# Layer 0's attention: another order of the transfers on the queue, inversion of the sums inside a period, scaling one group behind

### What is the reference?

```python
score = jnp.einsum('bhqd,bhkd->bhqk', q, k) / jnp.sqrt(jnp.float32(HEAD_DIM))
weights = jax.nn.softmax(score, axis=-1)
attn = jnp.einsum('bhqk,bhkd->bhqd', weights, v)
attn = attn.transpose(0, 2, 1, 3).reshape(B, S, EMB)
return _linear(attn, Wo, bo)
```

### Which lines change?

The loop over the groups on the DMA queue is written anew. The second half's maxima are stored, then comes the wait for the finished group, the stacks for the group after next, the gathering of the finished group's sums, the load of the second half's maxima, the store of the inverted sums, the first half of the next group. VectorE inverts the sums of group r - 2 after the tile k = 12 of period r, where it inverted those of r - 3 before the first tile. GpSimd scales group r - 2 in round r instead of r - 4, and splits the output weights in round 0. After the loop one group is left to scale instead of three.

```diff
-    CONSTANTS_AT = 9
+    CONSTANTS_AT, INVERT_AT = 9, 12
@@ the DMA queue
+                store_max(0, 0)
+                load_max(0, 0)
                 for r in range(NR):
-                    store_max(r, 0)
-                    load_max(r, 0)
-                    if r >= 2:
-                        sp.wait_ge(avs_done, r)
-                        gather_sums(sp, g, r - 2)
-                    if r >= 3:
-                        store_inverse(r - 3)
                     store_max(r, 1)
+                    if r >= 1:
+                        sp.wait_ge(avs_done, r + 1)
+                        if r + 2 < NR:
+                            load_stacks(sp, g, r + 2)
+                        gather_sums(sp, g, r - 1)
                     load_max(r, 1)
-                    if r >= 3:
-                        load_inverse(r - 3)
-                    if r >= 1 and r + 2 < NR:
-                        sp.wait_ge(avs_done, r + 1)
-                        load_stacks(sp, g, r + 2)
-                sp.wait_ge(avs_done, NR)
-                gather_sums(sp, g, NR - 2)
-                for r in range(NR - 3, NR - 1):
-                    store_inverse(r)
-                    load_inverse(r)
+                    if r >= 1:
+                        store_inverse(r - 1)
+                    if r + 1 < NR:
+                        store_max(r + 1, 0)
+                    if r >= 1:
+                        load_inverse(r - 1)
+                    if r + 1 < NR:
+                        load_max(r + 1, 0)
@@ GpSimd
+                    if r == 0:
+                        split_on_pool(pool, o.w_raw, o.w_hi, o.w_lo, o.loaded, o.split_done, 48)
                     if r == 2:
-                        split_on_pool(pool, o.w_raw, o.w_hi, o.w_lo, o.loaded, o.split_done, 48)
-                    if r >= 4:
                         for i, count in enumerate(g.all_stores):
                             pool.wait_ge(g.parts_stored[i], count)
-                        normalise(r - 4)
-                for r in range(NR - 4, NR - 1):
-                    normalise(r)
+                    if r >= 2:
+                        normalise(r - 2)
+                normalise(NR - 2)
@@ VectorE
                 for r in range(NR):
-                    if r >= 3:
-                        invert(r - 3)
                     for k in range(AU):
                         tile_max(r, k)
                         if k == 2 and r >= 1:
                             turn_max(r - 1, 1)
+                        if k == INVERT_AT and r >= 2:
+                            invert(r - 2)
                         if k == 18:
                             turn_max(r, 0)
                 turn_max(NR - 1, 1)
                 constants.start(dve)
-                invert(NR - 3)
                 constants.round_rhs(dve)
                 invert(NR - 2)
```

### What does the profiler show before the change?

How to read it: one execution, slowest core, us unless ns; L and a number is a source line. 1 busy time by engine, 2 the same in 40 slices (tenths; PEclk the granted TensorE clock), 3 DMA queues, 4 the chain that set the end, 5 groups by cost and what they waited for, 6 DMA issues and landing times. The chain is left out here.

```text
span 1503.0 us, 24542 instructions
## 1 busy us (share of the span) xinstructions
PE 1389.0 (92%) x8330; PEld 1127.9 (75%) x8330; DVE 879.6 (59%) x1696; ACT 681.5 (45%) x1106; POOL 361.8 (24%) x354
## 2 busy tenths in 40 slices
PE   6899999699999999999999899999978988997894
PEld 4555444588888888888888777888867876787783
DVE  6689786755555555555555744444446647655555
ACT  4267566243444344434443355555543344454431
POOL 0101222311122112211221312333340035633100
PEclk9789787889999999999999999999999969999996
DMA  8712320112111111111110013555523133433000
GB/s 284 206 30 40 79 41 16 61 53 63 42 42 42 63 42 42 42 63 42 42 43 27 15 35 78 142 136 142 146 77 120 57 114 102 132 104 99 24 1 28
DMA packets 60805, 111.11 MB, mean 74 GB/s; under 512 B 11959, under 2 KB 31865, under 8 KB 59849
## 3 DMA queue, kind: packets, MB, share of 16 engines
q1 hardware_dynamic: 58873, 105.20, 24.4%
q0 software_dynamic: 1872, 5.13, 1.0%
HBM read 91.04 MB, written 19.10 MB: 73 GB/s over the span
## 5 line engine op out<-in xcount | busy, mean ns | idle before, releaser
L1273 DVE TENSOR_TENSOR hidden_l<-silu_l,up_l 128x512 f32<-128x512 f32 x128 | 88.0, 688 | 220.5 <-ACT silu_l L1211 220.5
L1211 ACT ACTIVATE silu_l<-gate_l 128x512 f32<-128x512 f32 x128 | 76.6, 599 | 309.3 <-PE up_l L77 309.3
L838 DVE TENSOR_REDUCE maxima<-a_scores 128x1 f32<-128x512 f32 x256 | 160.9, 680 | 38.4 <-PE a_scores L788 38.1
L813 ACT ACTIVATE probs<-b_scores 128x1024 f32<-128x1024 f32 x128 | 131.0, 1025 | 71.9 <-PE b_scores L748 71.9
L1244 POOL TENSOR_TENSOR gu_lo_l<-gu_raw_l,gu_hi_l 128x1024 fp32r<-128x1024 f32 x31 | 74.4, 2399 | 298.3 <-ACT gu_hi_l L1203 298.3
L77 PE MATMUL out_l<-dn_hi_l,h_lo_l 128*128 128x256 f32 x512 | 144.9, 283 | 0.0
L76 PE MATMUL out_l<-dn_lo_l,h_hi_l 128*128 128x256 f32 x512 | 144.9, 283 | 0.0
L75 PE MATMUL out_l<-dn_hi_l,h_hi_l 128*128 128x256 f32 x512 | 144.7, 283 | 0.0
L1297 DVE SCALAR_TENSOR_TENSOR x_sb<-out_l,cw,x_sb 128x256 f32<-128x256 f32 x256 | 109.0, 478 | 22.4 <-PE out_l L77 18.1
L1279 DVE TENSOR_TENSOR h_lo_l<-hidden_l,h_hi_l 128x512 fp32r<-128x512 f32 x128 | 102.1, 797 | 3.2
L75 PE MATMUL gate_l<-xnT_hi_n,gu_hi_l 128*128 128x512 f32 x256 | 101.1, 395 | 2.3 <-DVE xnT_lo_n L192 2.3
(11 more groups left out here) (527 smaller groups left out, 3539.9 us busy)
## 6 DMA issues: line engine op xcount, KB each, us to landing
gu_raw_l<-w_units SPq DMA_DIRECT2D x32, 512.0 KB, 3.9
spread_l<-cw_rows SPq DMA_DIRECT2D x64, 256.0 KB, 3.8
dn_raw_l<-w_units SPq DMA_DIRECT2D x32, 256.0 KB, 2.6
k_stack<-k_stacks SPq DMA_DIRECT2D x16, 384.0 KB, 6.2
staged_l<-w_experts SPq DMA_DIRECT2D x24, 256.0 KB, 2.7
up_raw_l<-w SPq DMA_DIRECT2D x40, 128.5 KB, 3.3
dn_raw_l<-w SPq DMA_DIRECT2D x40, 128.0 KB, 2.0
k_stacks<-kq_parts SPq DMA_DIRECT2D x8, 512.0 KB, 4.1
```

The costliest lines, as they stand in the source:

```text
L813: act.activation(probs[u % 4][:, :, :], b_scores[:, u % 2, :, :], ACT.Exp, scale=SCALE).then_inc(exp_done, 1)
L838: dve.tensor_reduce(maxima[k // 16][:, row, kh:kh + 1], a_scores[:, (AU * r + k) % A_BANKS, :], X, ALU.max).then_inc(a_read, 1)
L1211: act.activation(silu[:, q % 2, :], gate[:, q % 2, :], ACT.Silu).then_inc(silu_done, 1)
L1273: dve.tensor_tensor(hidden[:, q % 2, :], silu[:, q % 2, :], up[:, q % 2, :], ALU.mult).then_inc(hidden_done, 1)
```

### How fast was the old version?

| | us |
|---|---|
| median of three runs | 1516.91 (1505.22 to 1525.0) |
| the profiled execution | 1504.83, its span 1503.0 |
| VectorE's waits for the gathered sums between 62 and 250 us | 6.3 in 5 times, the longest 3.6 |
| starts of VectorE's inversions | 120.68, 142.46, 167.06, 195.41, 222.75 |
| VectorE's last tile of maxima ends | 249.24 |
| ScalarE's last copy of the stage (`avs`) | 270.64, takes 0.60 |
| GpSimd's last scaling instruction (`attn_lo`) | 275.93, takes 1.26 |
| stacks, median from issue to landing: keys, queries | 5.4, 7.0 |
| gathered sums, median from issue to landing | 1.7 |

### What happened to the run time?

The edit cost 1.9% of the run time.

The changed kernel takes 1538.48 us, the median of nine runs (1529.87 to 1548.85), against 1516.66 us before (nine runs, 1499.64 to 1525.0): a ratio of 1.0187, interval 1.0136 to 1.0237. The median is 21.8 us higher. The ratio is that of the means of the fast runs, which leaves out the two of the kernel before that are over 1.5% above its fastest, so it is higher than that of the two medians. The profiled execution has a span of 1533.7 us, 30.7 us over that of before, whose profiled execution lies near the fastest of its runs.

A forecast was written before the change was run, and what follows sets the result against it. VectorE bounds layer 0's attention at full clock, TensorE at the low one. Five periods of 27 and one of 23 make 158 us against 151, +7; the stage's end gives back 6: net about +1, 1517 us, 1498 to 1534.

The forecast's parts named there:

- The queueing: On the DMA queue, small transfers queue behind stacks; the inversion waits up to 4.8 us for its sums in five periods.
- the length of a period: In layer 0's attention, a period takes about 26 us at full clock, 27 to 28 at the low one.
- the wait hides behind TensorE: At the low clock TensorE bounds a period, so VectorE's wait for sums is hidden; a period takes 27 to 28 us.
- 17 lost us: In attention before the change, three long periods follow the 3.58 us wait and clock drop, costing some 17 us.
- Its way to slower: Every attention period waits and also runs at the low clock, the second half's maxima adding to it: near 1540 us.
- The end of the stage: After the last group, one group left to scale instead of three, its sums gathered earlier: about 6 us go.
- The second half's maxima: Loaded last behind the stacks on the DMA queue, they come as late as the sums, up to 4.8 us.
- The case without queueing: If nothing queued behind the stacks, the inversion's wait is 1.8 us, the clock might hold, time near 1495 us.

### Why was the prediction wrong?

The forecast was 1517 us, 1498 to 1534, no change; measured were 1538.48 us, 1.0187 of the time before.

**The main cause** is that the large loads of the stacks (four transfers of 384 and 192 KB, 1.15 MB of keys and queries for each group) were put on the queue ahead of the sums and of the second half's maxima. Both small transfers then land only with them. VectorE stands 5.1 to 5.7 us before a tile in five periods, TensorE starves behind it, and its clock then falls to the lower level. With the stacks alone moved behind the two small transfers the kernel took 1501.54 us, 0.9909 of the time before, the waits were 1.1 us in all, and the clock stayed at 0.99 (both in an execution of 1486.48 us, near the fastest). With stacks of an eighth of the columns in the same order it took 1518.26 us, 1.0036 of the time before.

**The queueing was forecast rightly.** It was read from one store of maxima that had landed late behind stacks, and the wait was put at up to 4.8 us in five periods. Measured: 5.10, 5.51, 5.71, 5.28 and 5.08 us, a little over that, in exactly the periods that load stacks. The Trainium skill, DMA: Bandwidth & Descriptors, section "Queues, rings and completion order", says that on each engine descriptors are consumed in ring order. The 4.5 us from the last issue of the sums to their use, against 1.1 without large stacks ahead, agree. With stacks of an eighth of the bytes ahead it was 1.1 again, so it is their bytes that hold the sums back.

**The step that failed is the length of a period.** The prediction took 26 us at full clock or 27 to 28 at the low one, and wrote that at the low clock the wait hides behind TensorE; so it counted five periods of 27 us. The inversions stand 31.6, 30.1, 34.0, 33.9 and 26.2 us apart. The first four distances hold a low stretch and a wait; the last holds a low stretch alone, since the sixth inversion does not wait. Counted from VectorE's last tile of one group to that of the next, the five periods with a wait took 29.9 to 34.0 us, 32.2 on average where 27 was forecast, and the one without took 20.8 where 23 was forecast. So the stretch from 98 us to the last tile took 183 us instead of the forecast 158. The wait and the low clock do not overlap but follow each other: the first half of a period runs at 1.00, then comes the wait, at 1.00 (0.96 in one of the five), and then the clock falls to about 0.54 and stays there for 10 to 22 us. The period pays both. From 208.73 to 230.80 TensorE is busy for 21.22 of 22.07 us and VectorE for 14.62: the wait is over by then and hides nothing.

The two parts add up to what was lost. VectorE's waits for the sums grew from 6.3 to 26.7 us, by 20.4, and its waits for TensorE's tiles, from 98 us to the last tile, from 19.3 to 29.8, by 10.5. Together that is 30.9 us; VectorE's last tile came 31.7 us later. The second part fits the low clock. The mean clock up to VectorE's last tile was 0.84 over 151.3 us and is 0.79 over 183.0; as it has two levels, 1.00 and 0.50, that is 48 and 77 us at the lower one (twice the missing share times the length), 29 us more. A pair of tiles of maxima takes 2.16 us from start to start at the lower level and 1.27 at the full one (ten tiles in 6.33 us), so a microsecond there loses 0.41, and 29 lose some 12, as an estimate.

**The clock's dependence on waits was seen but not used.** The profile before had one wait of 3.58 us, and the clock fell with it (0.67 between 163.30 and 167.06 us, 0.50 behind). The period that opens with this wait, from the end of one group's tiles to the end of the next's, took 31.3 us, against 21.8 for the one ahead of it (timeline of VectorE, the instruction behind a group's last tile):

```profile
163.31 0.17 DVE L843 TENSOR_REDUCE row_max<-maxima 128x8 f32<-128x16 f32 x1
...
194.62 0.17 DVE L843 TENSOR_REDUCE row_max<-maxima 128x8 f32<-128x16 f32 x1
```

So the price of a wait and its fall together stood in the trace. The prediction set 17 lost us beside that wait, and then put five waits of a greater size into the kernel without adding its fall to each. Its way to slower, every period with a wait and a low clock, near 1540 us, is nearly what was measured; it was left outside the range. The Trainium skill, TensorE: Matmul & The Clock Gate, section "HAM oscillation", describes a kernel whose gaps for DMA throttle TensorE again and again. This trace agrees: five waits, five falls from 1.00 to about 0.54.

**The end of the stage** was put at 6 us of gain. The gap between ScalarE's last copy and the next stage's first inversion went from 8.56 to 1.44 us, a gain of 7.1. The term was right. The last period itself is 1.6 us longer (21.8 to 23.4 us from the end of VectorE's last `row_max` to the copy's end).

**The second half's maxima** were said to come as late as the sums. In the changed kernel that is hidden by VectorE's own wait: TensorE waits 0.4 us for them in all. Taking away VectorE's wait alone uncovered it: with the sums gathered ahead of the stacks and the maxima still behind, TensorE waited 28.8 us for them and the kernel took 1552.75 us; with the inversion moved behind tile 22 it waited 13.2 us for them, and 7.9 more for the next group's first half, which that move itself holds back in the queue, and the kernel took 1546.79. The prediction said that it would only add to the other.

**The case without queueing** was given a wait of 1.8 us and about 1495 us. The run with stacks of an eighth of the columns had four waits of 1.8 to 3.1 us and took 1518 us, at a mean clock of 0.79: three of these waits are followed by low stretches, and the clock did not hold. By the medians about half of the 37 us between the changed order and the stacks put last is in the bytes ahead, and the other half goes with the place of issue.

Of the 30.7 us between the two profiled spans, 26.2 arise up to the start of the next stage (306.01 against 279.80). The other 4.5 us lie in later stages, which the change does not touch; no run here explains them.

### What carries over to other kernels?

A load that nobody needs for a whole period belongs behind the small transfers that an engine is about to wait for, even if its own condition is met first: a queue's order should follow who waits next, not which event comes first. When two small transfers sit behind the same large one, freeing the first only shows the second. And a stall that starves TensorE, as the five of 5 us did here, is priced as the stall plus the low stretch behind it, one after the other, in every period that has it; the trace before had one such stall, of 3.6 us, to take both prices from.

### What did the runs show of the hardware that was not expected?

Taking away VectorE's wait made the kernel no faster: with the sums freed and the maxima late, the mean clock up to the last tile was 0.69 against 0.79, and the time 1.0224 of that before against 1.0187, with intervals that overlap (1.0131 to 1.0317, 1.0136 to 1.0237). There TensorE itself stood for up to 6.4 us.

Short waits differ in what follows. In the kernel before, waits of 0.64 and 0.77 us at a period's head left the clock at 1.00 (inversions at 120.68 and 142.46 us), while one of 0.62 us at 195.41, 9 us after a low stretch had ended, was followed by a mean clock of 0.76 between 197.3 and 200.0 and 0.55 behind it, and one of 0.63 us at 222.75, again 9 us after a low stretch, by 0.54 from 226.0 to 240.9. What tells them apart was not tried.
